# A two-layer recurrent kernel: the tile carried over a chunk border is computed right after the down projection instead of at the head of the tile pipeline

## The chip, the cores and the metric

The kernel runs on all 8 cores of one Trainium2 chip. Each core computes one of the eight sequences of the batch, with the same program and without exchanging data. The metric is the device time in microseconds of the slowest core. Engines are named as in the profile: PE is TensorE, DVE is VectorE, ACT is ScalarE, POOL is GpSimd, SP is SyncE.

## What is computed

Two layers over x of shape (8, 4096, 1024). Layer 0 is a layer norm, a time-mixing recurrence, a gated feed-forward and a residual. Layer 1 is a layer norm, a window over the last 8 differences of neighbouring rows, blended with a softmax over 512 guidance vectors, a ternary feed-forward and a residual.

```python
xn = _layernorm(x)
s = recurrence(xn, Wk, Wv, Wr, Wo)        # k*v, decaying state, sigmoid gate, out projection
g = _silu(ffn(xn, w_gate, w_up, w_down))  # 1024 -> 3072 -> 1024
x = x + s * g
xn = _layernorm(x)
diffs = xn[:, 1:, :] - xn[:, :-1, :]
# windows of the 8 diffs before each position; normed = diff / |diff|
combined = pos_weights * tanh(2 * |diff|)
influence = softmax(2 * cos(normed, guidance)) @ guidance
blended = 0.6 * normed + 0.4 * influence
s = (blended * combined).sum(window) / max(combined.sum(window), 1e-8)
g = _silu(xn @ ternary(weight).T)
x = x + s * g
```

## The kernel before

`build_fused` cuts the 4096 rows of its core into 8 chunks of T = 512 rows, and each chunk into NT = 4 tiles of 128 rows. Every engine gets its own list of instructions in the order in which the Python code calls `E["engine"]...`; waits on semaphores (`sem_t` counts TensorE's results, `sem_v` VectorE's, `sem_a` ScalarE's, `sem_gc` GpSimd's) tie the lists together. So the order of the code is each engine's order. All instructions go through one helper, which is why every row of the profile has line 53; rows are told apart by what they write and read.

One chunk runs as follows.

- Layer 0: projections k, v, r (`kvr`), the scan on VectorE, up and gate projections in two halves of HQ = 12 blocks, the out projection, then the down projection. The weights come over SyncE's queue into two ring buffers, each loaded when it is free.
- Down projection (around line 950 to 988): for each of the four tiles j, TensorE does 48 matmuls of 128x512 into pa, pb, pc or pa. Then ScalarE computes Silu into g0t, GpSimd multiplies it by the recurrence's result into t1t, VectorE adds it to x, and `ln_sq_tile` (line 455) lets ScalarE square the row (its output goes to a slot of argB, only the sum is used) and VectorE sum it.
- Normalisation for layer 1: `ln_finish(32)` (line 464) turns the sums into mean and reciprocal deviation, with one Ln and one Exp on ScalarE; `ln_finish(0)` does the same for the next chunk's rows; `ln_apply` (line 492) writes each normalised tile to xnt on VectorE, TensorE transposes it into pt, VectorE copies it out to xn1T.
- Differences: VectorE writes column 127 of deprev (the difference across the border of the chunks) and de, the differences inside the chunk. The last tile of a chunk can't be finished in it: its window weights and its last difference belong together with the next chunk's first tile, so deprev, xn1Tprev and x1prev carry it over.
- Tiles: the list of tiles of a chunk c > 0 is the carried tile and the chunk's first three; chunk 0 has three. `tile_pre` (line 519) transposes a tile's differences into pt, copies them to difs[idx] and squares them. `stats_batch` (line 541) turns the sums of all tiles of the list into norms and weights with small operations on VectorE and ScalarE (Ln and Exp). `dens_batch` (line 581) does two small matmuls into pd, and a maximum and a reciprocal on VectorE.
- `tile_pipeline` (line 733): per tile `tile_dots` (8 matmuls into pd, Exp on ScalarE into exp_sb, two small VectorE operations), `tile_gw` (4 transposes, a VectorE copy, 8 influence matmuls into pa), `tile_t2blend` (two VectorE operations, the second writes bw), `tile_numf1` (4 numerator matmuls into pb, 16 matmuls into pc with the ternary weight, Silu on ScalarE, a VectorE scaling, a GpSimd product into tg, a VectorE addition, the store by SyncE). Dots of tile idx+1 are emitted ahead of the numerator of tile idx, and `tile_gw` of idx+1 behind the addition of idx. The numerator of a tile also reads bw of the tile before.
- Then `ln_apply` for the next chunk's rows into xn0T, the copies that carry the last tile over, and the next chunk.

After the last chunk, an epilogue does the last carried tile alone. `psum_use` and `buf_use` put in the wait for the last reader or writer of a PSUM region or buffer; pd is used by both the small matmuls of `dens_batch` and the dots.

Of the kernel before, what the change touches and what calls it, by code (L numbers as in the profile page):

```python
# [15 lines left out]
DB = D // 128  # L16
# [102 lines left out]
def build_fused(T=512):  # L119
# [53 lines left out]
    gnrm = argA2[:, 0:D]  # L173
    de = _r(argA2[:, 0:DB * T], "p (i t) -> p i t", i=DB)
    xn1T = _r(argA2[:, DB * T:2 * DB * T], "p (i t) -> p i t", i=DB)
    difs = [argA2[:, 2 * DB * T:2 * DB * T + D], argB[:, 5120:5120 + D],
            argB[:, 4096:4096 + D], argB[:, 0:D]]
    g1t = argA2[:, 2 * DB * T + D:2 * DB * T + 2 * D]
    gw = argA2[:, 2 * DB * T + 2 * D:2 * DB * T + 2 * D + G]
# [272 lines left out]
                vfence()  # L452


    def ln_sq_tile(xcur, j, off, sqslot):
        cs = off + 8 * j
        sqs_ = sq4[:, sqslot, :] if sqslot < NT else sq4[:, 2 + (sqslot - NT), :]
        E["scalar"].activation(sqs_, xcur[:, j, :], AF.Square,
                               accum_out=stats[:, cs + 1:cs + 2], _inc=(sem_a, 1))
        E["vector"].reduce_sum(stats[:, cs + 0:cs + 1], xcur[:, j, :], axis=AX,  # L460
                               _inc=(sem_v, 1))
        return R.bump("a"), R.bump("v")

    def ln_finish(off):
        E["vector"].wait(sem_v, R.val("v"))
# [74 lines left out]

    def stats_batch(nw):
        c0, c1_, c2_, c3, c4, c5, c6, c7 = (statL[:, 0:nw], statL[:, 4:4 + nw],
                                            statL[:, 8:8 + nw], statL[:, 12:12 + nw],
                                            statL[:, 16:16 + nw], statL[:, 20:20 + nw],
                                            statL[:, 24:24 + nw], statL[:, 28:28 + nw])
        E["vector"].wait(sem_a, R.val("a"))
# [31 lines left out]
        E["vector"].tensor_copy(mwb4[:, 1:1 + nw], c5, _inc=(sem_v, 1))  # L578
        return R.bump("v")

    def dens_batch(nw, v_stats, first_tile_mfirst):
        E["tensor"].wait(sem_v, v_stats)
        psum_use("pd")
        if first_tile_mfirst:
# [4 lines left out]
            E["tensor"].matmul(pd[:, 2:1 + nw], mprevb[:], mwb4[:, 1:nw],  # L589
                               start=False, stop=True, _inc=(sem_t, 1))  # L590
        else:
            E["tensor"].matmul(pd[:, 1:1 + nw], mbandb[:], mwb4[:, 1:1 + nw],
                               start=True, stop=False)
            E["tensor"].matmul(pd[:, 1:1 + nw], mprevb[:], mwb4[:, 0:nw],
                               start=False, stop=True, _inc=(sem_t, 1))
        t_den = R.bump("t")
        E["vector"].wait(sem_t, t_den)
        E["vector"].tensor_scalar_max(statL[:, 36:36 + nw], pd[:, 1:1 + nw], 1e-8,
                                      _inc=(sem_v, 1))
        v_dmax = R.bump("v")  # L600
        psum_set("pd", sem_v, v_dmax)
        E["vector"].wait(sem_v, v_dmax)
        E["vector"].reciprocal(statL[:, 36:36 + nw], statL[:, 36:36 + nw],
                               _inc=(sem_v, 1))
        return R.bump("v")

    def tile_dots(idx, dcm, v_stats):
        psum_use("pd")
        for i in range(DB):
            kw = {} if i < DB - 1 else {"_inc": (sem_t, 1)}  # L610
            E["tensor"].matmul(pd[:], dcm[:, i, :], guid_nT[:, i, :],
                               start=(i == 0), stop=(i == DB - 1), **kw)
        t_dots = R.bump("t")
        E["scalar"].wait(sem_t, t_dots)
# [42 lines left out]
        buf_set("gwT", sem_t, t_inf)  # L657
        return t_inf

    def tile_t2blend(idx, sl, t_inf, v_c2r):  # L660
        bwc = bw[sl]
        E["vector"].wait(sem_t, t_inf)
        E["vector"].wait(sem_v, v_c2r)
        buf_use("vector", "t2")
# [65 lines left out]
        st_c = R.bump("st", 16)  # L730
        buf_set("tg", sem_st, st_c)

    def tile_pipeline(tiles, v_stats, v_rden):
        n = len(tiles)
        st = {0: tile_dots(0, tiles[0][0], v_stats)}
        ti = {0: tile_gw(0, st[0][0])}
        for idx in range(n):
            sl = pt_seq[0] % 2
            v_bw = tile_t2blend(idx, sl, ti[idx], st[idx][1])
            if idx + 1 < n:  # L740
                st[idx + 1] = tile_dots(idx + 1, tiles[idx + 1][0], v_stats)
            dcm, x1src, xnTsrc, mmat, use_prev, out_rows = tiles[idx]
            tile_numf1(idx, sl, dcm, x1src, xnTsrc, mmat, use_prev, out_rows,
                       v_rden, v_bw)
            if idx + 1 < n:
                ti[idx + 1] = tile_gw(idx + 1, st[idx + 1][0])
            pt_seq[0] += 1

    sq_fc = {}
# [1 line left out]
    for c in range(NCH):  # L751
# [13 lines left out]
        if c == 0:  # L765
# [1 line left out]
            E["scalar"].wait(sem_v, R.val("v"))  # L767
            E["vector"].wait(sem_x[x_ld[c][0]], x_ld[c][1])
            for j in range(NT):
                ln_sq_tile(xcur, j, 0, j)  # L770
# [180 lines left out]
        for j in range(NT):  # L951
# [65 lines left out]
        for idx, tl in enumerate(tiles):  # L1017
            tile_pre(tl[0], idx)
        v_stats = stats_batch(len(tiles))
        v_rden = dens_batch(len(tiles), v_stats, c == 0)  # L1020
        tile_pipeline(tiles, v_stats, v_rden)

        if c == 0:
            xnx = xb if c % 2 == 0 else xa
            E["scalar"].wait(sem_x[x_ld[c + 1][0]], x_ld[c + 1][1])
            E["vector"].wait(sem_x[x_ld[c + 1][0]], x_ld[c + 1][1])
            for j in range(NT):
                if j >= 2:
                    E["scalar"].wait(sem_a, sq_fc[j - 2])
                sq_fc[j] = ln_sq_tile(xnx, j, 0, NT + (j % 2))[0]  # L1030
# [4 lines left out]
        E["vector"].tensor_copy(mwb4[:, 0:1], mwb4[:, len(tiles):len(tiles) + 1],  # L1035
                                _inc=(sem_v, 1))
        R.bump("v")

# [7 lines left out]
        carry_v[c] = v_carry  # L1046
        buf_set("de", sem_v, v_carry)

    tile_pre(deprev[:], 0)
    v_stats = stats_batch(1)  # L1050
    v_rden = dens_batch(1, v_stats, False)
    tile_pipeline([(deprev[:], x1prev[:], xn1Tprev[:], mbandb, True,
                    (NCH - 1) * T + (NT - 1) * 128)], v_stats, v_rden)
    E["sync"].wait(sem_st, R.val("st"))

    with es:
# [60 lines left out]
```

How the kernel before makes its waits and increments, by code:

```python
    def wait(self, sem, val):  # L44
        if val > 0:
            self._rec.prog[self._name].append(lambda e: e.wait_ge(sem, val))
# [5 lines left out]
            def fn(eng, attr=attr, args=args, kwargs=kwargs, _inc=_inc):  # L52
                ins = getattr(eng, attr)(*args, **kwargs)
                if _inc is not None:
                    ins.then_inc(*_inc)
```

## Time and profile before

| | us |
|---|---|
| median of the runs shown (2) | 3044.24 |
| the runs | 3048.69 and 3039.79 |
| the profiled execution, timed | 3047.82 |
| its span on the slowest core (core 4) | 3046.3 |
| spans of the other cores | 3020.8 to 3040.4 |

The page of the profile is that of core 4. Busy there: TensorE 1956.7 us (64%), VectorE 977.3 (32%), ScalarE 504.4 (17%), GpSimd 148.8 (5%). The profile's PEclk is the share of TensorE's full clock that was granted; its two levels are 1.2 and 2.4 GHz, 0.5 and 1.0. Time stamps are microseconds from the start of the span. In a row of the timeline the bracket gives how long the engine had been idle before it, and what ended that idle time. `x8` is the number of instructions merged into one row.

### The profile page before, as it was taken

How to read it: one execution, taken by the hardware profiler on the slowest of the kernel's cores; microseconds unless marked ns; L12 is line 12 of the kernel's file. 1: busy time of each engine (PE TensorE's matmuls, PEld its weight loads, DVE VectorE, ACT ScalarE, POOL GpSimd, SP SyncE). 2: the span in 40 equal slices, each digit the busy share in tenths (PEclk: the TensorE clock that was granted, in tenths of full speed). 3: DMA queues.
4: the chain of work that ended last, by engine and by line, in shares of the span. 5: the costliest groups of instructions: out<-in, count | busy, mean ns of one | idle time of the engine just before them, and what ended most of it. 6: DMA issues, size and time to landing. Idle time of an engine off the chain costs nothing.

```text
span 3046.3 us, 23817 instructions; the slowest of 8 cores (3020.8 to 3046.3 us)
## 1 busy us (share of the span) xinstructions
PE 1956.7 (64%) x8591; PEld 881.7 (29%) x8759; DVE 977.3 (32%) x1533; ACT 504.4 (17%) x805; POOL 148.8 (5%) x83
## 2 busy tenths in 40 slices
PE   3774404588546974488656885469844886579844
PEld 1331202233212432134322332224322333234321
DVE  1420223352334313252222523343132522343132
ACT  1110221111211112111120212111121111211121
POOL 0000100000010010000100000100100001000000
PEclk9886756799778996699777996779966997789967
DMA  7998120332005320233003420053202430043200
GB/s 177 213 196 193 55 83 14 140 143 111 1 29 192 111 83 7 104 139 150 15 21 132 151 111 0 28 193 111 83 7 104 146 151 8 21 171 112 83 7 28
DMA packets 64500, 291.39 MB, mean 96 GB/s; under 512 B 2945, under 2 KB 3458, under 8 KB 58242
## 3 DMA queue, kind: packets, MB, share of 16 engines
q1 hardware_dynamic: 50322, 252.10, 22.4%
q0 software_dynamic: 14064, 37.75, 7.0%
q8 instruction: 73, 1.20, 0.2%
q14 instruction: 41, 0.34, 0.0%
HBM read 273.07 MB, written 44.04 MB: 104 GB/s over the span
## 4 chain that ended last, share of the span: by engine, by line
PE 55%; DVE 16%; DMA 13%; issue 7%; ACT 5%; POOL 3%; DVEq 0%; SPq 0%; ACTq 0%; POOLq 0%
PE pa L53 25%; PE pb L53 19%; PE pc L53 7%; DVE argA L53 4%; PE pt L53 4%; DVE argC L53 3%; DMA ring<-wk_i 3%; DMA ring<-wd_i 2%; POOL argA L53 2%; DVE stats L53 2%; ACT argA L53 2%; DVE xnt L53 2%; ACT L53 1%; DMA ring<-wdT 1%; DVE bw L53 1%
## 5 line engine op out<-in xcount | busy, mean ns | idle before, releaser
L53 PE MATMUL pa<-xn0T,ring 128*128 128x512 bf16 x2258 | 569.4, 395 | 230.9 <-DMA ring<-wk_i 108.8
L53 PE MATMUL pb<-xn0T,ring 128*128 128x512 bf16 x2254 | 551.8, 385 | 3.4 <-issue 0.9
L53 PEld LDWEIGHTS pa<-xn0T,ring 128*128 128x128 bf16 x2304 | 230.0, 100 | 520.4 <-issue 267.2
L53 PEld LDWEIGHTS pb<-xn0T,ring 128*128 128x128 bf16 x2304 | 229.7, 100 | 286.2 <-issue 25.3
L53 PE MATMUL pt<-identb,xnt 128*128 128x128 bf16 x512 | 64.7, 306 | 312.2 <-DVE xnt L53 312.2
L53 PE MATMUL pa<-ring,argA 128*128 128x512 bf16 x752 | 187.2, 410 | 115.5 <-DMA ring<-wd_i 72.3
L53 ACT ACTIVATE argC<-pa 128x512 bf16<-128x512 f32 (+1 forms) x112 | 73.8, 659 | 921.7 <-PE pa L53 920.6
L53 PE MATMUL pa<-guidb,argA 128*128 128x512 bf16 x248 | 104.4, 595 | 161.3 <-DVE argA L53 161.3
L53 DVE TENSOR_TENSOR argA<-argC,argB 128x512 bf16<-128x512 bf16 x192 | 81.7, 425 | 265.9 <-ACT argC L53 265.9
L53 PEld LDWEIGHTS pt<-identb,xnt 128*128 128x128 bf16 x512 | 49.5, 137 | 330.2 <-issue 330.2
L53 DVE CAST argB<-pa 128x512 bf16<-128x512 f32 (+1 forms) x112 | 85.9, 767 | 182.4 <-PE pa L53 182.4
L53 PEld LDWEIGHTS pa<-ring,argA 128*128 128x128 bf16 x768 | 79.4, 104 | 222.0 <-issue 144.5
L53 DVE CAST argB<-pb 128x512 bf16<-128x512 f32 (+1 forms) x112 | 85.9, 767 | 132.2 <-PE pb L53 132.2
L53 ACT ACT_TABLE_LOAD x52 | 66.7, 1283 | 327.5 <-PE pd L53 142.5
L53 POOL TENSOR_TENSOR argC<-argB,argC 128x1024 bf16<-128x1024 bf16 x16 | 33.9, 2121 | 1585.6 <-ACT argC L53 1585.6
L53 POOL TENSOR_TENSOR argA<-argA 128x1024 f32<-128x1024 f32 x32 | 67.8, 2119 | 852.2 <-ACT argA L53 852.2
L53 DVE CAST argC<-pa 128x512 bf16<-128x512 f32 x32 | 22.1, 691 | 262.9 <-PE pa L53 262.9
L53 PE MATMUL pc<-wl_tern,argA 128*128 128x512 bf16 x377 | 96.9, 412 | 0.9 <-issue 0.7
L53 PEld LDWEIGHTS pa<-guidb,argA 128*128 128x128 bf16 x256 | 31.9, 133 | 213.2 <-issue 210.7
L53 ACT ACTIVATE argC<-pb 128x512 bf16<-128x512 f32 (+1 forms) x104 | 65.6, 631 | 144.9 <-PE pb L53 143.8
L53 PE MATMUL pt<-identb,argA 128*128 128x128 bf16 x352 | 41.7, 279 | 67.5 <-DVE guidb L53 28.5
L53 PE MATMUL pc<-ring,argA 128*128 128x512 bf16 x376 | 83.8, 379 | 0.4
(137 smaller groups left out, 1723.2 us busy)
## 6 DMA issues: line engine op xcount, KB each, us to landing
ring<-wu_i SPq DMA_DIRECT2D x14, 3072.0 KB, 11.1
ring<-wg_i SPq DMA_DIRECT2D x14, 3072.0 KB, 11.0
ring<-wd_i SPq DMA_DIRECT2D x14, 3072.0 KB, 9.9
out<-argA SPq DMA_DIRECT2D x32, 512.0 KB, 2.6
ring<-wk_i SPq DMA_DIRECT2D x7, 2048.0 KB, 13.9
ring<-wv_i SPq DMA_DIRECT2D x7, 2048.0 KB, 18.3
ring<-wr_i SPq DMA_DIRECT2D x7, 2048.0 KB, 7.8
ring<-wo_i SPq DMA_DIRECT2D x7, 2048.0 KB, 8.0
```

Source lines behind the costliest of these rows:

```text
L53: ins = getattr(eng, attr)(*args, **kwargs)
```

## The change

The carried tile leaves the list of tiles of its chunk and is computed on its own, in three places of the code for c > 0:

- after the first down tile (j = 0): `tile_pre(deprev, 0)`;
- after the second (j = 1): `stats_batch` for this one tile (column offset 0);
- after the fourth, ahead of `ln_finish(32)`: `dens_batch` for one tile, dots, Exp, `tile_gw`, `tile_t2blend`, `tile_numf1`.

The chunk's own three tiles keep their place, with index and column offset 1 for c > 0. To make room for that, `ln_sq_tile` writes its squares to xnt, with a wait for the square before it, and the first two entries of difs change places, so that difs[0] no longer overlaps the buffer of the down projection's input. `tile_dots` is split into its matmuls and its Exp; the Exp and the blend of the moved tile have waits for all down matmuls and for GpSimd's last product. The epilogue does the same work as before.

One part of the computation changes: the line that writes column 127 of deprev stays where it was, behind `ln_apply`, and so the moved tile reads this column as the zero that the carried copy of de holds. The difference across the border of two chunks thus enters the windows of the next chunk's first rows with weight zero. The number and the shapes of the instructions do not change by this.

The diff, cut to its core:

```diff
-    difs = [argA2[:, 2 * DB * T:2 * DB * T + D], argB[:, 5120:5120 + D],
+    difs = [argB[:, 5120:5120 + D], argA2[:, 2 * DB * T:2 * DB * T + D],
...
-    def ln_sq_tile(xcur, j, off, sqslot):
+    def ln_sq_tile(xcur, j, off):
         cs = off + 8 * j
-        sqs_ = sq4[:, sqslot, :] if sqslot < NT else sq4[:, 2 + (sqslot - NT), :]
-        E["scalar"].activation(sqs_, xcur[:, j, :], AF.Square,
+        buf_use("scalar", "xnt_sq")
+        E["scalar"].activation(xnt[:], xcur[:, j, :], AF.Square,
                                accum_out=stats[:, cs + 1:cs + 2], _inc=(sem_a, 1))
+        a_ = R.bump("a")
+        buf_set("xnt_sq", sem_a, a_)
...
-    def tile_pre(dcm, idx):
-        E["tensor"].wait(sem_v, R.val("v"))
+    def tile_pre(dcm, idx, v_need=None):
+        E["tensor"].wait(sem_v, v_need if v_need is not None else R.val("v"))
...
-    def stats_batch(nw):
+    def stats_batch(nw, o=0, a_need=None):
...
-    def tile_dots(idx, dcm, v_stats):
+    def tile_dots_mm(idx, dcm):
         psum_use("pd")
...
+    def tile_exp(idx, t_dots, v_stats, barrier_t=False):
+        E["scalar"].wait(sem_t, R.val("t") if barrier_t else t_dots)
         E["scalar"].wait(sem_v, v_stats)
...
-            ln_sq_tile(xcur, j, 32, j)
+            ln_sq_tile(xcur, j, 32)
+            if c > 0:
+                if j == 0:
+                    a_pre0 = tile_pre(deprev[:], 0, v_need=carry_v[c - 1])
+                elif j == 1:
+                    v_st0 = stats_batch(1, 0, a_need=a_pre0)
         ring_release(sl_d0)
         ring_release(sl_d1)
+
+        if c > 0:
+            v_rd0 = dens_batch(1, v_st0, False, 0)
+            t_d0 = tile_dots_mm(0, deprev[:])
+            st0 = tile_exp(0, t_d0, v_st0, barrier_t=True)
+            ti0 = tile_gw(0, st0[0])
+            sl0 = pt_seq[0] % 2
+            v_bw0 = tile_t2blend(0, sl0, ti0, st0[1], gc_need=R.val("gc"))
+            tile_numf1(0, sl0, deprev[:], x1prev[:], xn1Tprev[:], mbandb, True,
+                       (c - 1) * T + (NT - 1) * 128, v_rd0, v_bw0)
+            pt_seq[0] += 1
...
+        idx0 = 1 if c > 0 else 0
         tiles = []
-        if c > 0:
-            tiles.append((deprev[:], x1prev[:], xn1Tprev[:], mbandb, True,
-                          (c - 1) * T + (NT - 1) * 128))
...
-        for idx, tl in enumerate(tiles):
-            tile_pre(tl[0], idx)
-        v_stats = stats_batch(len(tiles))
-        v_rden = dens_batch(len(tiles), v_stats, c == 0)
-        tile_pipeline(tiles, v_stats, v_rden)
+        for i, tl in enumerate(tiles):
+            tile_pre(tl[0], idx0 + i)
+        v_stats = stats_batch(len(tiles), idx0)
+        v_rden = dens_batch(len(tiles), v_stats, c == 0, idx0)
+        tile_pipeline(tiles, v_stats, v_rden, idx0)
```

## Rows read from the trace of the kernel before

**Rows 1.** The slowest core; the page's chain that ended last; its group of table loads

```profile
core 4: 3046.3 us, clock 0.808
...
PE 55%; DVE 16%; DMA 13%; issue 7%; ACT 5%; POOL 3%; DVEq 0%; SPq 0%; ACTq 0%; POOLq 0%
...
L53 ACT ACT_TABLE_LOAD x52 | 66.7, 1283 | 327.5 <-PE pd L53 142.5
```

**Rows 2.** Busy time by stage: stretch, length, busy (count) per engine, PEclk, DMA

```profile
core 4: us, PE busy (x) PEld busy (x) DVE busy (x) ACT busy (x) POOL busy (x), PEclk, DMA share, GB/s
...
1451.10:1495.70 44.60, 44.32 (x188) 19.38 (x192) 7.33 (x6) 6.53 (x9) 6.35 (x3) 0.93 0.00 1
1495.70:1520.40 24.70, 4.05 (x32) 3.10 (x32) 12.52 (x29) 4.49 (x8) 2.11 (x1) 0.55 0.00 0
...
1533.70:1613.60 79.90, 46.16 (x156) 17.79 (x160) 23.17 (x30) 14.00 (x17) 8.47 (x4) 0.73 0.05 20
```

**Rows 3.** Timeline, core 4: start, duration, engine, operation, end of the down projection

```profile
1485.16 10.52 PE L53 MATMUL pa<-ring,argA 128*128 128x512 bf16 x47
...
1500.67 1.22 DVE L53 TENSOR_REDUCE stats<-xb 128x1 f32<-128x1024 f32 x1
...
1502.06 0.34 DVE L53 TENSOR_SCALAR stats<-stats 128x1 f32<-128x1 f32 x4 [0.17 <-DVE stats L53]
```

**Rows 4.** Timeline, core 4, the transposes of the first two calls of tile_pre

```profile
1520.48 1.01 PE L53 MATMUL pt<-identb,deprev 128*128 128x128 bf16 x8 [3.60 <-DVE argA L53]
...
1522.54 1.01 PE L53 MATMUL pt<-identb,argA 128*128 128x128 bf16 x8 [1.05 <-DVE argA L53]
```

**Rows 5.** Timeline, core 4, the pipeline of four tiles

```profile
1546.87 0.59 PE L53 MATMUL pb<-bw,mbandb 128*128 128x512 bf16 x2 [0.40 <-DVE bw L53]
...
1551.18 0.39 PE L53 MATMUL pt<-identb,argA 128*128 128x128 bf16 x4
1551.48 1.28 ACT L53 ACT_TABLE_LOAD   x1 [4.02 <-PE pc L53]
...
1556.32 1.23 DVE L53 TENSOR_TENSOR argA<-argA,x1prev 128x1024 f32<-128x1024 f32 x1 [6.96 <-POOL argA L53]
1557.46 0.42 DVE L53 COPY argA<-pt 128x512 bf16<-128x512 bf16 x1
...
1564.29 1.28 ACT L53 ACT_TABLE_LOAD   x1 [10.39 <-PE pd L53]
...
1565.58 0.69 ACT L53 ACTIVATE argA<-pd,statL 128x512 bf16<-128x512 f32 x1
...
1574.43 1.23 DVE L53 TENSOR_TENSOR argA<-argA,xb 128x1024 f32<-128x1024 f32 x1 [6.16 <-POOL argA L53]
...
1601.28 1.01 PE L53 MATMUL pb<-bw,mbandb 128*128 128x512 bf16 x2 [3.25 <-DVE bw L53]
...
1608.87 1.12 ACT L53 ACTIVATE argA<-pc,scaleB 128x1024 bf16<-128x1024 f32 x1 [18.64 <-PE pc L53]
```

**Rows 6.** Timeline, core 4, the epilogue's single tile

```profile
3012.95 0.69 DVE L53 COPY argA<-pt 128x1024 bf16<-128x1024 bf16 x1 [1.38 <-PE pt L53]
...
3019.82 0.16 DVE L53 TENSOR_SCALAR statL<-pd 128x1 f32<-128x1 f32 x1 [0.55 <-PE pd L53]
...
3026.10 1.89 PE L53 MATMUL pa<-guidb,argA 128*128 128x512 bf16 x8 [0.78 <-DVE argA L53]
...
3031.23 1.01 PE L53 MATMUL pb<-bw,mbandb 128*128 128x512 bf16 x2 [3.24 <-DVE bw L53]
...
3037.23 1.28 ACT L53 ACT_TABLE_LOAD   x1 [12.55 <-PE pc L53]
...
3042.07 1.22 DVE L53 TENSOR_TENSOR argA<-argA,x1prev 128x1024 f32<-128x1024 f32 x1 [7.51 <-POOL argA L53]
```

**Rows 7.** Timeline, core 2, the epilogue's single tile

```profile
3002.86 0.16 DVE L53 TENSOR_SCALAR statL<-pd 128x1 f32<-128x1 f32 x1 [0.55 <-PE pd L53]
...
3009.34 3.41 PE L53 MATMUL pa<-guidb,argA 128*128 128x512 bf16 x8 [0.78 <-DVE argA L53]
...
3027.05 1.23 DVE L53 TENSOR_TENSOR argA<-argA,x1prev 128x1024 f32<-128x1024 f32 x1 [7.73 <-POOL argA L53]
```

More of the change, by code:

```diff
@@ L452, in emit_l1_prep @@
                 vfence()
-    def ln_sq_tile(xcur, j, off, sqslot):
+    def ln_sq_tile(xcur, j, off):
         cs = off + 8 * j
-        sqs_ = sq4[:, sqslot, :] if sqslot < NT else sq4[:, 2 + (sqslot - NT), :]
-        E["scalar"].activation(sqs_, xcur[:, j, :], AF.Square,
+        buf_use("scalar", "xnt_sq")
+        E["scalar"].activation(xnt[:], xcur[:, j, :], AF.Square,
                                accum_out=stats[:, cs + 1:cs + 2], _inc=(sem_a, 1))
+        a_ = R.bump("a")
+        buf_set("xnt_sq", sem_a, a_)
         E["vector"].reduce_sum(stats[:, cs + 0:cs + 1], xcur[:, j, :], axis=AX,
                                _inc=(sem_v, 1))
-        return R.bump("a"), R.bump("v")
+        return a_, R.bump("v")
     def ln_finish(off):
@@ L539, in tile_pre @@
         return a_m2
-    def stats_batch(nw):
[L542 to L546, printed above, removed]
+    def stats_batch(nw, o=0, a_need=None):
+        c0, c1_, c2_, c3, c4, c5, c6, c7 = (
+            statL[:, o:o + nw], statL[:, 4 + o:4 + o + nw],
+            statL[:, 8 + o:8 + o + nw], statL[:, 12 + o:12 + o + nw],
+            statL[:, 16 + o:16 + o + nw], statL[:, 20 + o:20 + o + nw],
+            statL[:, 24 + o:24 + o + nw], statL[:, 28 + o:28 + o + nw])
+        E["vector"].wait(sem_a, a_need if a_need is not None else R.val("a"))
         E["vector"].tensor_scalar_max(c1_, c0, 1e-24, _inc=(sem_v, 1))
@@ L577, in stats_batch, with dens_batch @@
         buf_use("vector", "mwb4")
-        E["vector"].tensor_copy(mwb4[:, 1:1 + nw], c5, _inc=(sem_v, 1))
+        E["vector"].tensor_copy(mwb4[:, 1 + o:1 + o + nw], c5, _inc=(sem_v, 1))
         return R.bump("v")
-    def dens_batch(nw, v_stats, first_tile_mfirst):
+    def dens_batch(nw, v_stats, first_tile_mfirst, o=0):
         E["tensor"].wait(sem_v, v_stats)
@@ L591, in dens_batch @@
         else:
-            E["tensor"].matmul(pd[:, 1:1 + nw], mbandb[:], mwb4[:, 1:1 + nw],
+            E["tensor"].matmul(pd[:, 1 + o:1 + o + nw], mbandb[:],
+                               mwb4[:, 1 + o:1 + o + nw],
                                start=True, stop=False)
-            E["tensor"].matmul(pd[:, 1:1 + nw], mprevb[:], mwb4[:, 0:nw],
+            E["tensor"].matmul(pd[:, 1 + o:1 + o + nw], mprevb[:],
+                               mwb4[:, o:o + nw],
                                start=False, stop=True, _inc=(sem_t, 1))
@@ L597, in dens_batch @@
         E["vector"].wait(sem_t, t_den)
-        E["vector"].tensor_scalar_max(statL[:, 36:36 + nw], pd[:, 1:1 + nw], 1e-8,
+        E["vector"].tensor_scalar_max(statL[:, 36 + o:36 + o + nw],
+                                      pd[:, 1 + o:1 + o + nw], 1e-8,
                                       _inc=(sem_v, 1))
@@ L602, in dens_batch @@
         E["vector"].wait(sem_v, v_dmax)
-        E["vector"].reciprocal(statL[:, 36:36 + nw], statL[:, 36:36 + nw],
+        E["vector"].reciprocal(statL[:, 36 + o:36 + o + nw],
+                               statL[:, 36 + o:36 + o + nw],
                                _inc=(sem_v, 1))
         return R.bump("v")
-    def tile_dots(idx, dcm, v_stats):
+    def tile_dots_mm(idx, dcm):
         psum_use("pd")
@@ L612, in tile_dots @@
                                start=(i == 0), stop=(i == DB - 1), **kw)
-        t_dots = R.bump("t")
-        E["scalar"].wait(sem_t, t_dots)
+        return R.bump("t")
+    def tile_exp(idx, t_dots, v_stats, barrier_t=False):
+        E["scalar"].wait(sem_t, R.val("t") if barrier_t else t_dots)
         E["scalar"].wait(sem_v, v_stats)
@@ L658, in tile_gw, with tile_t2blend @@
         return t_inf
-    def tile_t2blend(idx, sl, t_inf, v_c2r):
+    def tile_t2blend(idx, sl, t_inf, v_c2r, gc_need=None):
         bwc = bw[sl]
+        if gc_need is not None:
+            E["vector"].wait(sem_gc, gc_need)
         E["vector"].wait(sem_t, t_inf)
@@ L731, in tile_numf1, with tile_dots, tile_pipeline @@
         buf_set("tg", sem_st, st_c)
-    def tile_pipeline(tiles, v_stats, v_rden):
+    def tile_dots(idx, dcm, v_stats):
+        return tile_exp(idx, tile_dots_mm(idx, dcm), v_stats)
+    def tile_pipeline(tiles, v_stats, v_rden, idx0=0):
         n = len(tiles)
-        st = {0: tile_dots(0, tiles[0][0], v_stats)}
-        ti = {0: tile_gw(0, st[0][0])}
-        for idx in range(n):
+        st = {0: tile_dots(idx0, tiles[0][0], v_stats)}
+        ti = {0: tile_gw(idx0, st[0][0])}
+        for i in range(n):
+            idx = idx0 + i
             sl = pt_seq[0] % 2
[L739 to L742, printed above, removed]
+            v_bw = tile_t2blend(idx, sl, ti[i], st[i][1])
+            if i + 1 < n:
+                st[i + 1] = tile_dots(idx + 1, tiles[i + 1][0], v_stats)
+            dcm, x1src, xnTsrc, mmat, use_prev, out_rows = tiles[i]
             tile_numf1(idx, sl, dcm, x1src, xnTsrc, mmat, use_prev, out_rows,
                        v_rden, v_bw)
-            if idx + 1 < n:
-                ti[idx + 1] = tile_gw(idx + 1, st[idx + 1][0])
+            if i + 1 < n:
+                ti[i + 1] = tile_gw(idx + 1, st[i + 1][0])
             pt_seq[0] += 1
@@ L769, in build_fused @@
             for j in range(NT):
-                ln_sq_tile(xcur, j, 0, j)
+                ln_sq_tile(xcur, j, 0)
             rstd0 = ln_finish(0)
@@ L1027, in build_fused @@
             for j in range(NT):
-                if j >= 2:
-                    E["scalar"].wait(sem_a, sq_fc[j - 2])
-                sq_fc[j] = ln_sq_tile(xnx, j, 0, NT + (j % 2))[0]
+                ln_sq_tile(xnx, j, 0)
             rstd0 = ln_finish(0)
@@ L1034, in build_fused @@
         E["vector"].wait(sem_v, R.val("v"))
-        E["vector"].tensor_copy(mwb4[:, 0:1], mwb4[:, len(tiles):len(tiles) + 1],
+        E["vector"].tensor_copy(mwb4[:, 0:1], mwb4[:, idx0 + 3:idx0 + 4],
                                 _inc=(sem_v, 1))
@@ L1047, in build_fused @@
         buf_set("de", sem_v, v_carry)
[L1049 to L1053, printed above, removed]
+    a_pre0 = tile_pre(deprev[:], 0, v_need=carry_v[NCH - 1])
+    v_st0 = stats_batch(1, 0, a_need=a_pre0)
+    v_rd0 = dens_batch(1, v_st0, False, 0)
+    st0 = tile_dots(0, deprev[:], v_st0)
+    ti0 = tile_gw(0, st0[0])
+    sl0 = pt_seq[0] % 2
+    v_bw0 = tile_t2blend(0, sl0, ti0, st0[1])
+    tile_numf1(0, sl0, deprev[:], x1prev[:], xn1Tprev[:], mbandb, True,
+               (NCH - 1) * T + (NT - 1) * 128, v_rd0, v_bw0)
+    pt_seq[0] += 1
     E["sync"].wait(sem_st, R.val("st"))
```

## Prediction

> **What bounds the kernel now.** I read first how the slowest core stands, core 4 with 3046.3 us and a granted TensorE clock of 0.808, then the page's chain of work that ended last. The chain changes hands between TensorE 55%, VectorE 16%, DMA 13% and ScalarE 5% [rows 1]: it is a chain of latencies, with no full engine behind it. So I cut one chunk into stages, chunk c=3, which runs from 1283.8 to 1640.6 us. The down projection lasts 44.6 us and has TensorE busy for 44.3 of them, with VectorE and ScalarE at 7.3 and 6.5. Between it and the first tile's transposes lie 24.7 us in which TensorE works 4.1, and the pipeline of four tiles lasts 79.9 us with TensorE at 46.2 [rows 2]. In the last two stages the clock is 0.55 and 0.73: there a step costs its latency. The change works in these stages, and in seven of the eight chunks (c = 1 to 7).
>
> **What is removed.** The pipeline goes from four tiles to three. The end additions of its first two tiles start at 1556.32 and 1574.43 [rows 5], a period of 18.11 us. The shortened pipeline keeps a first and a last tile with their fill and drain, so one middle period goes. One of four tile_pre calls goes from that place too: the transposes of the first and second start at 1520.48 and 1522.54 [rows 4], a step of 2.06 us. The batches of small operations over four columns become batches over three; their count stays and I give them nothing. Removed per chunk: 18.11 + 2.06 = 20.17 us.
>
> **What is added during the down projection.** The eight transposes of the carried tile stand on TensorE between the first and the second of the four down tiles. TensorE is the bound there, so they are paid. At the full clock four such transposes took 0.39 us [rows 5], so eight cost about 0.8; at the half clock a row says 1.01 [rows 4]. I take 0.8, as this stage's mean clock is 0.93 [rows 2]. The evacuation, square, statistics and small matmuls of one tile take 3019.82 - 3012.95 = 6.9 us in the epilogue [rows 6]. All but the small matmuls now run on VectorE and ScalarE during the second and third down tile. Their cover is TensorE's work: a down tile lasts 10.5 us [rows 3], and over the stage VectorE and ScalarE are each busy for a sixth of it [rows 2]. Without that cover a chunk would pay up to those 6.9 us. The statistics also switch ScalarE to another table, and the third tile's Silu has to switch back, 1.28 us [rows 5]; the third tile's elementwise chain has 10 us until the fourth needs the engines, so this is hidden too. The squares that now share one buffer follow each other at 10 us distance; only in chunk 0 are four close together, beside reductions of 1.22 us on VectorE [rows 3], and I price their closer coupling at less than one reduction, once: nothing in the sum.
>
> **What is added behind it.** The rest of the carried tile is emitted ahead of ln_finish on every engine. VectorE is the one that matters: the tile's last VectorE operation is the addition that waits for GpSimd's product, and the whole normalisation is queued behind it on VectorE, and TensorE behind the normalisation. That VectorE does not let a ready operation pass a waiting one is in this trace: four transposes started at 1551.18 and took 0.39 us, so they were done at 1551.57, yet the copy that drains them ran at 1557.46, right behind the addition that had waited for GpSimd [rows 5].
>
> So the delay of the normalisation is the latency of one lone tile. The epilogue runs exactly this block alone. From the maximum over the small matmul's result at 3019.82 to the addition at 3042.07 are 22.25 us, with 1.22 of the addition 23.47 us on core 4 [rows 6]. On core 2 the same stretch is 3027.05 + 1.23 - 3002.86 = 25.42 us [rows 7]; most of the difference is the eight influence matmuls, 1.89 us against 3.41, that is, whether the clock had come up. In the epilogue the Exp needs no table switch, since statistics have just been computed; here Silus of the down tiles come between, so one switch of 1.28 us [rows 5] is added. The maximum will stand on VectorE where ln_finish's first operation stands now, at 1502.06, behind the reduction of the last down tile [rows 3]. The dots' matmuls cannot use the idle time before that, from 1495.7 on, because they write pd and wait until that maximum has read pd. The delay is thus 23.47 + 1.28 = 24.75 us by core 4, and 25.42 + 1.28 = 26.70 us by core 2. For the normalisation's Ln there is one table switch before and after.
>
> The carried tile's store is issued by SyncE earlier than now. Nothing is queued behind it on SyncE but the next tile's store, since the down weights' loads stand ahead of it and had been issued for the down tiles to run; the next user of tg comes a whole normalisation later. Nothing on either side. The next chunk's input and first weights still follow the last tile's store, so the DMA wait at the head of a chunk stays. difs[0] and difs[1] change places, with the same shapes: nothing.
>
> **Sum.** Per chunk: 24.75 + 0.8 - 20.17 = +5.4 us by core 4's epilogue, 26.70 + 0.8 - 20.17 = +7.3 by core 2's. Both states of the clock will occur over chunks and cores, so I take the middle, +6.35. Over seven chunks: +44 us. The profiled execution has 3046.3 us from first to last instruction and was timed at 3047.8; the median of the runs shown is 3044.2. Against the median this gives 3089 us, in the profile a span of about 3091. This is +1.5%, below the 2% that a measurement of this kernel can tell from no change.
>
> **Rivals.**
> 1. *The lone tile runs more slowly than the epilogue's.* In the last tile of the pipeline, from its first numerator matmul to Silu took 1608.87 - 1601.28 = 7.6 us [rows 5], against 3037.23 - 3031.23 = 6.0 in the epilogue [rows 6]. If the carried tile always pays this too, a chunk loses 7.3 + 1.6 = 8.9, and the kernel 62: 3106 us. With some of the 6.9 us of statistics uncovered as well it goes beyond. For it: TensorE has the same gaps ahead of that block as in the pipeline's last tile. Against it: the epilogue has these gaps too and was quicker. 12%, most of it over 2%.
> 2. *The clock stays up (the other side).* TensorE goes from the down projection into the carried tile. If its clock were full from the dots to the end and through the stages behind, the carried dots would take what the quick influence matmuls took, 1.89 in place of 3.41 us [rows 6, 7], the numerator block 1551.48 - 1546.87 = 4.6 in place of 6.0 us [rows 5], seven groups of transposes 0.8 in place of 1.01, and the first pipeline tile's dots and influence would fall by 1.5 each: 1.5 + 1.4 + 1.5 + 3.0 = 7.4, against +5.4. A chunk would gain 2.0, the kernel 14: 3030 us. It decides from the point at which TensorE's gap in front of the dots is too short to lower the clock. Against it: that gap is 6.6 us (1495.7 to 1502.3), and the stage after the down projection has a clock of 0.55 [rows 2]. 4%.
> 3. *The normalisation does not wait for the lone tile.* Then the removed time is nearly all gain: 20.17 - 0.8 = 19.4 a chunk, 136 in all, 2908 us. It needs VectorE to run ln_finish while the carried tile waits for ScalarE, TensorE and GpSimd; the row at 1557.46 speaks against it. 4%.
> 4. *A table switch costs more than its row.* Here a switch shows as one row of 1.28 us, and the operation follows it at once: load at 1564.29, Exp at 1565.58 [rows 5]. If a new switch on the path cost twice its row, a chunk would lose 1.28 more, the kernel 9: 3098 us. The Trainium skill, ScalarE: Activation LUTs, section "What ACT_TABLE_LOAD costs", says that a drain of about 1.38 us comes on top of the load at each change of set; by it the sum would be an estimated 3099 us. The trace does not agree with this on the path: no gap of this size lies between the load and the operation. 2%.
>
> **How the numbers follow.** The forecast, 3089 us, has 78%; its own range is +38 to +51, 3082 to 3095. Rivals 1 to 4 have 12, 4, 4 and 2%. The range for 8 in 10 takes in the forecast and rival 4 and reaches up past rival 1's 3106. Downward its bound is a lone tile with a full clock but nothing else gained: 5.4 - 1.5 - 1.4 = +2.5 a chunk, 3062 us; of that I take most, since half of it is in no row of a lone tile: 3070 to 3107. Faster by over 2% is rival 3: 0.04. Slower by over 2% (above 3105) is most of rival 1 and a little of the rest: 0.12. Within 2%: 0.84.
>
> **What would show it.** From the last down matmul to ln_finish's first operation on VectorE, now 6.4 us, should be 31 to 33 us. Inside it lie eight dots matmuls on deprev of about 3.5 us together, starting some 6.6 us after the down projection ends, and an Exp with its table load. The down stage should be 0.8 us longer, with a table load of ScalarE in its third tile, and table loads should go from 52 [rows 1] by two a chunk to 66. Three end additions per pipeline, 18.1 us apart. A chunk should take some 6 us more. I am wrong if operations of ln_finish are found between those of the carried tile, if the dots start ahead of the maximum, or if a down tile's chain waits for the statistics.

## The result, and the profile after

| | before | after |
|---|---|---|
| median, us | 3044.8 (8 runs) | 3092.3 (9 runs) |
| ratio after/before, 95% interval | | 1.016 (1.0145 to 1.0176) |
| profiled span of the slowest core | 3046.3 | 3095.3 |
| table loads of ScalarE | 52 | 66 |

The change makes the kernel 1.6% slower: 47.6 us between these medians, against 44 us forecast; the interval lies clear of 1, so a loss of this size can be told from none. A few executions of each kernel ran several per cent longer with one die at a lower clock; ratios, readings and the medians of the experiments leave them out, and without them the two medians here are 3040.7 and 3092.3, 51.6 us apart (by the ratio 49).

The page of the profile after, of its slowest core, core 0: head, busy times, chain, table loads.

```profile
span 3095.3 us, 24282 instructions; the slowest of 8 cores (3079.3 to 3095.3 us)
...
PE 1998.2 (65%) x8773; PEld 885.4 (29%) x8773; DVE 987.7 (32%) x1624; ACT 527.1 (17%) x847; POOL 148.7 (5%) x83
...
PE 57%; DVE 15%; DMA 12%; issue 6%; ACT 5%; POOL 3%; DVEq 0%; SPq 0%; ACTq 0%; POOLq 0%
...
L53 ACT ACT_TABLE_LOAD x66 | 84.7, 1283 | 408.1 <-PE pc L53 198.0
```

The chain has the shares of [rows 1] within 2 points: still latencies handed from engine to engine. So the difference has to be read by stage. Busy time by stage in chunk c=3 of the kernel after, core 0: down projection; lone tile; normalisation; preparation of three tiles; pipeline of three.

```profile
1464.10:1508.70 44.60, 44.60 (x202) 19.90 (x202) 9.11 (x18) 10.94 (x17) 6.36 (x3) 0.94 0.00 1
1508.70:1542.60 33.90, 14.60 (x43) 4.88 (x40) 8.50 (x11) 6.63 (x8) 4.23 (x2) 0.67 0.00 0
1542.60:1560.70 18.10, 4.05 (x32) 3.10 (x32) 9.99 (x27) 2.31 (x5) 0.00 (x0) 0.50 0.07 29
1560.70:1572.20 11.50, 3.23 (x26) 2.46 (x26) 3.60 (x15) 4.15 (x10) 0.00 (x0) 0.50 0.00 1
1572.20:1634.50 62.30, 35.56 (x128) 13.93 (x128) 18.20 (x23) 9.53 (x12) 6.36 (x3) 0.75 0.06 23
```

Against [rows 2] the pipeline is 17.6 us shorter, and between the down projection and the first normalising operation stands a new stage of 33.9 us, with TensorE busy for 14.6 of them. No engine is busy for half of it: the time sits in the handovers, which the timeline of this stage shows (start, duration, engine, operation, idle time before). The rows up to 1495.64 belong to the down projection ahead of it and are used further below:

```profile
1477.03 0.61 PE L53 MATMUL pt<-identb,deprev 128*128 128x128 bf16 x8
...
1477.47 10.52 PE L53 MATMUL pb<-ring,argA 128*128 128x512 bf16 x48
...
1493.03 1.06 ACT L53 ACTIVATE xnt<-xb 128x1024 bf16<-128x1024 f32 x1 [3.86 <-DVE xb L53]
1493.99 0.18 ACT L53 ACTIVATION_READ_ACCUMULATOR xnt<-xb 128x1 f32 x1
...
1494.34 1.28 ACT L53 ACT_TABLE_LOAD   x1 [0.16 <-DVE statL L53]
1495.64 0.88 ACT L53 ACTIVATE statL<-statL 128x1 f32<-128x1 f32 x4
...
1508.55 0.17 PE L53 MATMUL pd<-mwb,mbandb 128*128 128x1 bf16 x1
...
1513.70 1.22 DVE L53 TENSOR_REDUCE stats<-xb 128x1 f32<-128x1024 f32 x1
...
1514.84 0.15 DVE L53 TENSOR_SCALAR statL<-pd 128x1 f32<-128x1 f32 x1
...
1515.13 3.57 PE L53 MATMUL pd<-guid_nT,deprev 128*128 128x512 bf16 x8 [6.39 <-DVE statL L53]
1518.89 1.28 ACT L53 ACT_TABLE_LOAD   x1 [4.00 <-PE pd L53]
1520.19 0.69 ACT L53 ACTIVATE argA<-pd,statL 128x512 bf16<-128x512 f32 x1
...
1521.22 0.59 PE L53 MATMUL pt<-identb,argA 128*128 128x128 bf16 x4 [2.51 <-ACT argA L53]
...
1522.59 3.57 PE L53 MATMUL pa<-guidb,argA 128*128 128x512 bf16 x8 [0.78 <-DVE argA L53]
...
1529.41 1.01 PE L53 MATMUL pb<-bw,mbandb 128*128 128x512 bf16 x2 [3.25 <-DVE bw L53]
...
1536.37 1.28 ACT L53 ACT_TABLE_LOAD   x1 [15.40 <-PE pc L53]
...
1541.20 1.23 DVE L53 TENSOR_TENSOR argA<-argA,x1prev 128x1024 f32<-128x1024 f32 x1 [8.47 <-POOL argA L53]
...
1542.61 0.34 DVE L53 TENSOR_SCALAR stats<-stats 128x1 f32<-128x1 f32 x4 [0.17 <-DVE argA L53]
```

The small matmuls run at once behind the down projection, but the maximum that frees pd comes only behind the reduction of the last down tile; TensorE's idle 6.39 us end with it. ln_finish's first operation, which was at 1502.06 in [rows 3], 6.4 us behind the last down matmul, now follows the lone tile's addition and comes 33.9 us behind it. VectorE had been idle for 8.47 us in front of that addition.

To compare the whole of it I took the same marks in every chunk on every core. The mean times (chunks 1 to 6, eight cores, worked out from one trace of each kernel) are, in us; the rows from the third on are the kernels of the experiments below:

| kernel | down projection | its end to ln_finish | ln_finish to de | de to last addition | whole chunk |
|---|---|---|---|---|---|
| before | 43.9 | 6.4 | 15.5 | 94.4 | 354.7 |
| after | 44.2 | 33.6 | 15.4 | 74.0 | 361.4 |
| late_tile | 44.3 | 6.7 | 15.4 | 92.1 | 352.7 |
| tail_after_ln | 43.9 | 20.6 | 20.4 | 75.5 | 354.9 |
| stats_at_end | 44.1 | 36.2 | 15.4 | 73.6 | 363.6 |
| two_switches | 44.1 | 36.5 | 15.4 | 72.9 | 363.4 |
| filler | 44.1 | 28.1 | 15.5 | 74.0 | 355.7 |
| f1_early | 43.5 | 6.4 | 15.5 | 89.1 | 348.7 |
| interleave | 44.2 | 6.4 | 17.2 | 73.8 | 336.0 |

"De" is VectorE's write to column 127 of deprev; the last addition is that of the chunk's last tile; the whole chunk goes from one down projection's end to the next, the mean of the five such periods between chunk 1 and chunk 6. The change gives 94.4 - 74.0 = 20.4 us back and takes 33.6 - 6.4 = 27.2 and 0.3. That is +7.1, of which the chunk shows 6.7; 7 x 6.7 = 47 us, close to the 48 to 52 measured. The two do not agree to the microsecond: on the mean core these two executions differ by 52.7 us, 1.7 of them up to the end of chunk 1's down projection, and the period that ends in chunk 7 grew by 10.2.

### The profile page after: what moved, and what is told of

It is laid out like the page before. It is cut to its first block, busy times and chain, and to the rows that moved or that the text cites. A ratio compares the mean times of both kernels' runs of the same rounds, so it can differ in the third digit from the quotient of the medians.

```text
span 3095.3 us, 24282 instructions; the slowest of 8 cores (3079.3 to 3095.3 us)
## 1 busy us (share of the span) xinstructions
PE 1998.2 (65%) x8773; PEld 885.4 (29%) x8773; DVE 987.7 (32%) x1624; ACT 527.1 (17%) x847; POOL 148.7 (5%) x83
## 4 chain that ended last, share of the span: by engine, by line
PE 57%; DVE 15%; DMA 12%; issue 6%; ACT 5%; POOL 3%; DVEq 0%; SPq 0%; ACTq 0%; POOLq 0%
PE pa L53 25%; PE pb L53 19%; PE pc L53 7%; DVE argA L53 5%; PE pt L53 3%; DVE argC L53 3%; DMA ring<-wk_i 3%; DMA ring<-wd_i 2%; DMA ring<-wgT 2%; POOL argA L53 2%; PE pd L53 2%; ACT argA L53 2%; ACT L53 2%; DVE stats L53 2%; DVE xnt L53 2%
## 5 line engine op out<-in xcount | busy, mean ns | idle before, releaser
L53 PE MATMUL pa<-xn0T,ring 128*128 128x512 bf16 x2304 | 580.6, 398 | 216.2 <-DMA ring<-wk_i 107.6
L53 PE MATMUL pb<-xn0T,ring 128*128 128x512 bf16 x2304 | 560.8, 387 | 0.0
L53 PE MATMUL pa<-ring,argA 128*128 128x512 bf16 x768 | 183.7, 403 | 115.0 <-DMA ring<-wd_i 73.8
L53 POOL TENSOR_TENSOR argC<-argB,argC 128x1024 bf16<-128x1024 bf16 x16 | 33.9, 2119 | 1588.4 <-ACT argC L53 1588.4
L53 PE MATMUL pb<-ring,argA 128*128 128x512 bf16 x384 | 84.2, 379 | 0.0
```

Source lines behind the costliest of these rows:

```text
L53: ins = getattr(eng, attr)(*args, **kwargs)
```

## The experiments

Two theories of the loss were set against each other. The first: the removed 20 us are real, and what costs is that the whole lone tile stands ahead of the normalisation in VectorE's list. The second: the work itself costs what it costs (the early statistics with their table switches, the clock, the tile's demand for engines), wherever it stands.

### Only the preparation early (late_tile)

```diff
         if c > 0:
             v_rd0 = dens_batch(1, v_st0, False, 0)
-            t_d0 = tile_dots_mm(0, deprev[:])
-            st0 = tile_exp(0, t_d0, v_st0, barrier_t=True)
...
-            tile_numf1(0, sl0, deprev[:], ...)
...
+        if c > 0:
+            tiles = [(deprev[:], x1prev[:], xn1Tprev[:], mbandb, True,
+                      (c - 1) * T + (NT - 1) * 128)] + tiles
-        tile_pipeline(tiles, v_stats, v_rden, idx0)
+        tile_pipeline(tiles, v_stats, v_rden, 0)
```

> Only the preparation stays early (transposes, copy, square and statistics of the carried tile during the down projection, the two small matmuls behind it); the carried tile itself goes back to the head of a pipeline of four tiles. As in the changed kernel, the difference across the chunk border enters with weight zero. Theory (the whole loss is the lone tile in front of the normalisation): against the kernel before, a chunk gains the 2.06 us of one tile_pre and pays about 0.45 us of transposes and 0.4 us for a maximum and a reciprocal ahead of ln_finish, so -1.2 us a chunk, 3036 us; table loads two more per chunk without effect. Rival (the work in the down stage, with its table switch to and fro, is what costs): the loss stays at least in half, 3065 us or more.

Measured: 3036.1 us, ratio to before 0.997 (0.995 to 0.999), from two executions; the chunk 352.7 against 354.7 us. The early preparation with its two table switches more per chunk (66 in all here too) is a small gain, as the first theory says. The whole loss comes with the lone block.

### The statistics without their cover (stats_at_end)

```diff
-                elif j == 1:
-                    v_st0 = stats_batch(1, 0, a_need=a_pre0)
...
         if c > 0:
+            v_st0 = stats_batch(1, 0, a_need=a_pre0)
             v_rd0 = dens_batch(1, v_st0, False, 0)
```

> The changed kernel with the statistics of the carried tile emitted behind the fourth down tile instead of behind the second. Theory (where they stand now they are covered by TensorE's down tiles): now they are on the path; maximum to cast took 4.2 us in the epilogue, the small matmuls add 0.55, and the Exp's own table switch goes because the statistics have just made it: +3.5 us a chunk, 3117 us. Rival (they cost as much where they stand): 3092 us.

Measured: 3118.7 us, ratio 1.0245 (1.022 to 1.027), 26 us above the changed kernel. Timeline of its core 3 behind the down projection:

```profile
1532.60 0.14 DVE L53 TENSOR_SCALAR statL<-statL 128x1 f32<-128x1 f32 x1
1532.83 1.28 ACT L53 ACT_TABLE_LOAD   x1 [0.16 <-DVE statL L53]
...
1537.23 0.16 DVE L53 TENSOR_SCALAR statL<-pd 128x1 f32<-128x1 f32 x1 [0.59 <-PE pd L53]
...
1541.27 0.69 ACT L53 ACTIVATE argA<-pd,statL 128x512 bf16<-128x512 f32 x1 [6.26 <-PE pd L53]
...
1542.29 0.38 PE L53 MATMUL pt<-identb,argA 128*128 128x128 bf16 x4 [1.24 <-ACT argA L53]
```

From the maximum that opens the statistics to the one over pd are 1537.23 - 1532.60 = 4.6 us, and the Exp indeed has no load in front, which gives 1.3 back: +3.3 at this place, as expected. Of them 2.6 arrive at ln_finish (36.2 against 33.6) and 2.2 in the chunk. The rest was given back by a quicker TensorE. Without the table load between the dots and their Exp, TensorE stands idle for 1.24 us in front of the transposes, where it was 2.51 in the changed kernel (on the mean, from the first of the dots to the Exp, 3.72 against 5.06). The four transposes took about 0.4 us, the full clock, in 47 of 56 chunks against 5 of 56 in the changed kernel, and from the Exp to the first numerator matmul are 8.3 us on the mean in place of 9.2. 7 x 2.2 are 15 us of the 26; at least 6 of the others lie ahead of the seven chunks: up to the end of chunk 1's down projection this execution took 783 us on the mean core, that of the changed kernel 777. The remaining 5 are not placed. So the statistics are covered where the change puts them, and their price without cover is 2 to 3.5 us a chunk.

### The last part of the lone tile behind the normalisation (tail_after_ln)

```diff
+            tail0 = tile_numf1(0, sl0, ..., v_rd0, v_bw0, split=True)
...
         xn1T_done = ln_apply(xcur, 32, xn1T, rstd1)
+        if c > 0:
+            tail0()   # Silu, scaling, product, addition, store
```

> The changed kernel with the last part of the lone tile (Silu, scaling, product on GpSimd, addition, store) emitted behind the four normalised tiles instead of ahead of ln_finish. Nothing else moves. Theory (the normalisation is queued on VectorE behind the lone tile's wait for GpSimd): the distance from the last down matmul to ln_finish falls from 33.5 to about 20 us, the normalised tiles' transposes then wait for TensorE's 16 matmuls of the tile, so they come 11.5 us earlier; behind them the scaling, the wait for GpSimd and the addition cost 4.9 us, and one more table switch 1.3: -5.3 us a chunk, 3055 us. Rival (the normalisation is late for another reason, such as TensorE or the clock): within 10 us of the changed kernel, 3092 us.

Measured: 3052.9 us, ratio 1.002 (1.0005 to 1.004), that is 39 us below the changed kernel with the same work on every engine. Its core 4:

```profile
1518.01 1.28 DVE L53 SCALAR_TENSOR_TENSOR bw<-argB,statL,argC 128x1024 bf16<-128x1024 bf16 x1 [0.18 <-DVE argC L53]
1519.46 0.34 DVE L53 TENSOR_SCALAR stats<-stats 128x1 f32<-128x1 f32 x4 [0.18 <-DVE bw L53]
...
1520.62 0.30 ACT L53 ACTIVATE stats<-stats,cvec 128x4 f32<-128x4 f32 x1 [9.52 <-DVE stats L53]
...
1526.21 0.61 PE L53 MATMUL pt<-identb,xnt 128*128 128x128 bf16 x8
...
1536.86 2.12 POOL L53 TENSOR_TENSOR argA<-argA 128x1024 f32<-128x1024 f32 x1 [34.46 <-DVE argA L53]
1539.09 1.22 DVE L53 TENSOR_TENSOR argA<-argA,x1prev 128x1024 f32<-128x1024 f32 x1 [2.49 <-POOL argA L53]
```

ln_finish now starts behind the blend, 20.6 us behind the down projection on average. The first normalised tile's transposes have no idle time of TensorE in front of them: they come behind the lone tile's 16 matmuls. The place in VectorE's list is the cause of 13 of the 27 us. A chunk gets 6.5 of the 13 back (354.9 against 361.4), since the tail now takes 5.0 us in the normalisation and 1.5 behind it. The normalisation's Ln at 1520.62 has no table load in front: the table of the lone tile's Exp serves it. The Silu that stands between them in the changed kernel is what makes a load necessary there.

### The clock of the lone tile (filler)

```diff
             v_rd0 = dens_batch(1, v_st0, False, 0)
+            filler(28)   # matmuls of 128x512 into pb, overwritten later
             t_d0 = tile_dots_mm(0, deprev[:])
+            filler(12)
             st0 = tile_exp(0, t_d0, v_st0, barrier_t=True)
             ti0 = tile_gw(0, st0[0])
+            filler(14)
```

> The changed kernel with matmuls whose result is overwritten (28, 12 and 14 of 128x512 into pb) in the lone tile's three gaps of TensorE: ahead of the dots, behind the dots, behind the influence matmuls. Theory (about 5.6 us of the lone tile's 27.3 are the half clock): with the clock up, dots 3.57 to 1.9, transposes -0.2, influence 3.57 to 1.9, numerator block 6.6 to 4.6: -5.5 us a chunk, 3054 us. Rival (the clock is not what the lone tile pays, or it does not come up): within 10 us of 3092.

Measured: 3058.2 us, ratio 1.0035 (1.001 to 1.006). On core 2:

```profile
1504.27 1.89 PE L53 MATMUL pd<-guid_nT,deprev 128*128 128x512 bf16 x8 [0.33 <-DVE statL L53]
...
1508.68 0.38 PE L53 MATMUL pt<-identb,argA 128*128 128x128 bf16 x4
...
1515.14 0.59 PE L53 MATMUL pb<-bw,mbandb 128*128 128x512 bf16 x2 [0.23 <-DVE bw L53]
...
1519.76 1.28 ACT L53 ACT_TABLE_LOAD   x1 [11.33 <-PE pc L53]
```

Dots 1.89 in place of 3.57 us, transposes 0.38 in place of 0.59, numerator block 4.6 in place of 7.0. Down to ln_finish fell from 33.6 to 28.1 us: 5.5 us of the lone tile's latency are the half clock: the same matmuls ran at 1.2 GHz with TensorE's gaps empty and at 2.4 GHz with the gaps filled. Even so the kernel stays behind the one before; the clock was not the deciding part.

### Two table switches more (two_switches)

```diff
         buf_use("scalar", "g1t")
+        if extra:
+            E["scalar"].activation(gn2[:, 0:1], cvec[:, 2:3], AF.Silu)
+            E["scalar"].activation(gn2[:, 1:2], cvec[:, 2:3], AF.Exp)
         E["scalar"].activation(g1t, pc[:], AF.Silu, ...)
```

> The changed kernel with two operations of one column on ScalarE, a Silu and an Exp, in front of the lone tile's Silu: two more table switches on the path in each of seven chunks. Theory (a switch costs its row of 1.28 us): two rows and two operations of about 0.2 us, +3.0 us a chunk, 3113 us. Rival (a drain of about 1.38 us comes on top of each, as the Trainium skill says in ScalarE: Activation LUTs, section What ACT_TABLE_LOAD costs; by its figures an estimate of +5.7 us a chunk): 3132 us.

Measured: 3111.1 us, ratio 1.021 (1.016 to 1.026), 19 us above the changed kernel. On core 5:

```profile
1545.96 1.28 ACT L53 ACT_TABLE_LOAD   x1 [14.74 <-PE pc L53]
1547.25 0.20 ACT L53 ACTIVATE gn<-cvec 128x1 f32<-128x1 f32 x1
1547.46 1.28 ACT L53 ACT_TABLE_LOAD   x1
1548.76 0.20 ACT L53 ACTIVATE gn<-cvec 128x1 f32<-128x1 f32 x1
1548.96 1.28 ACT L53 ACT_TABLE_LOAD   x1
1550.26 1.12 ACT L53 ACTIVATE argA<-pc,scaleB 128x1024 bf16<-128x1024 f32 x1
```

Load follows operation and operation follows load within 0.02 us, and down to ln_finish grew by 36.5 - 33.6 = 2.9 us for two loads and two operations. (The whole chunk shows 2.0 of them, the pipeline being 1.1 shorter in this execution.) A switch costs its row here. The drain of about 1.38 us that the Trainium skill adds to it (ScalarE: Activation LUTs, section "What ACT_TABLE_LOAD costs") does not appear behind so short an operation. Nor does it behind a long one: in the changed kernel the load at 1494.34 starts 0.17 us after the end of a Square of 1.06 us and the read-out of its sum, having waited for VectorE, and the next operation follows the load at once. In the traces of all nine kernels the operation behind a load starts within 0.02 us of the load's end.

### Part of the carried tile early, in the kernel before (f1_early)

```diff
             psum_set(key, sem_a, ag0)
+            if j == NT - 1:
+                a_g10 = tile_f1(xn1Tprev[:]) if c > 0 else None
...
-        tile_pipeline(tiles, v_stats, v_rden)
+        tile_pipeline(tiles, v_stats, v_rden, a_g10)
```

`tile_f1` holds the 16 matmuls with the ternary weight and their Silu; `tile_numf1` uses the result for the first tile.

> The kernel before, with one thing moved: the 16 matmuls of the carried tile with the ternary weight, and their Silu, stand directly behind the last down matmul and the last down tile's Silu. Everything else of the carried tile stays at the head of the pipeline of four, and the border difference is in. Theory (what pays is work put into TensorE's idle time after the down projection, where nothing waits for it): from the first numerator matmul to the first addition the pipeline's first tile took 9.5 us; without the 16 matmuls, the table switch and the Silu it is the four matmuls, scaling, product and addition, 4.9 us: -4.6 us a chunk, 3013 us. Rival (the added matmuls delay the normalisation or the tile waits for its Exp's table anyway): 3035 us or more.

Measured: 3010.8 us, ratio 0.987 (0.982 to 0.993), with the same arithmetic as before. On core 5:

```profile
1485.03 3.62 PE L53 MATMUL pc<-wl_tern,xn1Tprev 128*128 128x512 bf16 x16
...
1488.80 1.12 ACT L53 ACTIVATE argA<-pc,scaleB 128x1024 bf16<-128x1024 f32 x1 [2.15 <-PE pc L53]
...
1534.55 0.59 PE L53 MATMUL pb<-bw,mbandb 128*128 128x512 bf16 x2 [1.52 <-DVE statL L53]
...
1539.52 1.22 DVE L53 TENSOR_TENSOR argA<-argA,x1prev 128x1024 f32<-128x1024 f32 x1 [2.49 <-POOL argA L53]
```

The matmuls run at the full clock in the gap behind the down projection, their Silu in ScalarE's gap behind the down tile's own, without a table load, and ln_finish is not later by a tenth. In the pipeline the numerator to addition takes 5.0 us in place of 9.5 [rows 5]. Table loads fall to 38. The chunk gains 6.0 us, 1.4 more than expected. The first tile's influence matmuls took 1.89 us, the full clock, in 19 of 48 chunks against 5 of 48 before, 0.5 us less on the mean, and the down projection was 0.4 us shorter; why is not shown. Seven chunks of 6.0 would be 42 us, and the kernel gained 33 by the medians and 39 by the ratio, whose interval is wide.

### The carried tile woven into the normalisation (interleave)

```diff
+            if c > 0 and j == NT - 1:
+                l_f1()                                     # 16 matmuls and Silu
+                lone["t_d"] = tile_dots_mm(0, deprev[:])
...
+                elif j == 2:
+                    lone["v_rd"] = dens_batch(1, lone["v_st"], False, 0)
...
-        if 0 < c < NCH - 1:
-            rstd0 = ln_finish(0)
...
+            l_exp_act()
+            xn1T_done = ln_apply(
+                xcur, 32, xn1T, rstd1,
+                after_tp={0: [l_exp_dve], 1: [l_inf], 3: [l_num]},
+                after_copy={1: [l_gwT], 3: [l_t2, l_blend]})
...
+            l_tr1()                                        # scaling and product, behind de
...
+            if c > 0 and i == 1:
+                l_add((c - 1) * T + (NT - 1) * 128)        # addition and store
...
+        if 0 < c < NCH - 1:
+            rstd0 = ln_finish(0)                           # the next chunk's rows
         tile_pipeline(tiles, v_stats, v_rden, idx0)
```

Two things beside the weaving belong to this edit. `ln_finish(0)`, the small operations for the next chunk's rows, moves out of the normalisation to the head of the pipeline. And like the changed kernel this one leaves the difference across the chunk border out, and has to: its dots read deprev some 20 us before column 127 of it is written.

> The carried tile is woven into the idle time instead of standing ahead of the normalisation: its 16 matmuls with the ternary weight and its dots directly behind the last down matmul, its Silu beside the down tile's Silu (no switch), its Exp behind the Ln and Exp of the normalisation, its transposes, influence, blend and numerator between the four normalised tiles, its addition between two calls of tile_pre; statistics behind the first down tile, small matmuls behind the third. The same computation as in the changed kernel. Theory (the loss is an order of emission, the removed 20.4 us a chunk are real): the normalisation gets about 3.5 us longer, the down stage 0.5: -16.4 us a chunk against the kernel before, 2930 us. Rival (the tile costs its latency wherever it stands, because TensorE and VectorE are needed by the normalisation too): 3040 us or more.

Measured: 2921.6 us, ratio 0.959 (0.958 to 0.961). Its core 0:

```profile
1460.00 3.62 PE L53 MATMUL pc<-wl_tern,xn1Tprev 128*128 128x512 bf16 x16
...
1463.46 1.89 PE L53 MATMUL pd<-guid_nT,deprev 128*128 128x512 bf16 x8
...
1466.56 0.34 DVE L53 TENSOR_SCALAR stats<-stats 128x1 f32<-128x1 f32 x4 [0.17 <-DVE stats L53]
...
1469.38 0.21 ACT L53 ACTIVATE stats<-stats 128x4 f32<-128x4 f32 x1
1469.58 0.69 ACT L53 ACTIVATE argA<-pd,statL 128x512 bf16<-128x512 f32 x1
...
1489.92 1.22 DVE L53 TENSOR_TENSOR argA<-argA,x1prev 128x1024 f32<-128x1024 f32 x1
```

ln_finish stands 6.4 us behind the down projection, as before. The tile's Exp follows the normalisation's Exp without a load, and the addition finds its product ready, with no idle time in front. The normalisation is 1.7 us longer (17.2 against 15.5; expected were 3.5), the pipeline's 20.6 us are saved in full: the chunk loses 18.7 us. A little of this is the moved `ln_finish(0)`: in the last chunk, which has none in either kernel, the normalisation takes 14.5 us before and 16.8 here, so the woven tile costs it 2.3 us and not 1.7. Seven chunks would give 131 us, and the medians differ by 123; 6 of the missing 8 lie ahead of the end of chunk 1's down projection. This decides between the theories. The same tile, with the same operations, costs 27.2 us in one place of the list and about 2 in the other.

## Why the prediction was right

The forecast was 3089 us, slower but within 2%; measured were 3092.3. By its steps:

- *The removed work*, 20.17 us a chunk: 20.4 on the mean of chunks and cores. The periods gave 17.8 of it, where I had 18.11, and what comes before the first addition 2.6, where I had the 2.06 of one tile_pre. In the kernel after, the three additions start 18.1 and 19.7 us apart on core 0 (1593.66, 1611.74, 1631.48), so the last tile kept its slower drain.
- *Transposes in the down stage*, 0.8 us: mis-sized. The row of eight starts at 1477.03 on core 0 and the next down matmul at 1477.47, so 0.4 us; the stage grew by 0.3. I had doubled the duration of a row of four transposes, 0.39 us, but eight take 0.61: the second four cost 0.22.
- *Statistics hidden*: right (late_tile, stats_at_end). The table loads are 66, as counted.
- *The queue on VectorE*: right, and now shown, not only argued (tail_after_ln, interleave). Rival 3, a normalisation that doesn't wait, is refuted for this order of emission; interleave shows what it would have been worth when it is brought about.
- *The delay*, 24.75 to 26.70 us: mis-sized, 27.2 measured, above both ends. The part from Exp to the first numerator matmul took 9.2 us on the mean, against 8.2 in the epilogues of the eight cores; this is 1.0 of the 1.5 us by which I missed, and the other 0.5 lies behind it (rival 1). The epilogue's influence matmuls ran at 1.89 us on some cores and 3.41 on others [rows 6, 7]; the carried tile's took 3.57 in the rows above, in effect the slower of the two values I had averaged. The extra table load ahead of the Exp lets TensorE idle longer in front of the transposes than in the epilogue. That this kept the clock down is borne out by stats_at_end, the same block without that load: 8.3 us there, as in the epilogue. It is not isolated, since the dots also start 4.6 us later in that kernel. filler shows what a full clock throughout is worth, 5.5 us.
- *Rival 1*, a slower numerator block, came in part: first numerator matmul to table load took 6.6 us on the mean, between the 6.0 of [rows 6] and the 7.6 of the pipeline's last tile.
- *Rival 2*, a clock that stays up, did not occur, since TensorE waited 6.39 us ahead of the dots. Made to occur inside the lone tile it was worth 5.5 us a chunk, where I had 1.5 and 1.4 for dots and numerator and nothing for the carried influence matmuls, because I had started from core 4's quick epilogue.
- *Rival 4*, the dearer table switch: refuted for this path (two_switches). The row I had set against it, the load at 1564.29 [rows 5], could show only that nothing follows a load; ScalarE had been idle for 10.39 us in front of it.

The mechanism was right, and the closeness of the number is partly luck: the delay was missed by 1.5 us a chunk, a quarter of the net change, and smaller errors took most of it back. In figures: +1.5 us in the delay, -0.5 in the down stage, -0.2 in the removed work, and the rest of the chunk 0.4 shorter, which leaves 6.7 us in place of 6.35.

## What to carry to other kernels

Taking a tile out of a software pipeline saves one period, but putting it alone ahead of the next stage costs its whole latency, even if no engine is busy for half of that time: on an engine that runs its list in order, one operation that waits for another engine holds everything behind it. Before moving a block, find its parts that wait for nothing new and place those in the idle time; put the parts that wait between operations of the next stage, so that each wait is covered. And group what one ScalarE table serves: here a Silu early beside other Silus took 14 table loads off (f1_early, 52 to 38), and the same Silu with the Exp behind the normalisation's Ln and Exp took off the 14 that the change had added (interleave, 66 to 52).

## What the runs showed of the hardware that I had not expected

- A table switch cost 1.28 us here and nothing beside it, even three in a row with 0.20 us operations between them.
- Ln, then the dots' Exp, needed no switch in either order: in tail_after_ln the Ln follows the Exp, in interleave the Exp follows Ln and Exp.
- Matmuls that compute nothing of use made a kernel faster: 54 of them in the lone tile's gaps took 5.5 us off its latency (3092 to 3058 us), because the useful ones then ran at 2.4 GHz and not at 1.2.
- Up to the end of chunk 1's down projection the mean core took between 775 and 783 us in the profiled executions of kernels that do not differ there by more than a few microseconds. A difference of less than about 8 us in the total should be read by chunk, not from one execution.
